# Own rows of the shift first, products next, other rows last, and one difference moved on DVE: a change to a fused attention kernel

## The diff under test

On TensorE a unit used to run: the shift by the rows that are not the head's own (start of the accumulation), the rough scores two units ahead, the shift by the head's own rows after a wait for the first half, then the 24 products of keys and queries. Now it runs: the shift by the head's own rows (start), the 24 products, the rough scores two units ahead, and, after a wait for the products, the shift by the other rows. On DVE the low part of unit 3 of the last step now stands ahead of the product of the query projection with the cosines; for the keys the product now stands, as before, ahead of the low part of unit 0.

```diff
                 n = 4 * g.number + u
                 if own:
-                    pe.wait_ge(shift_begun, n + 1)
-                else:
                     if n == 0:
                         pe.wait_ge(prep.four_k_ready, 1)
...
                     pe.wait_ge(max_ready, n + 1)
                     if not (g.first() and u < 2):
                         pe.wait_ge(pt_split, n - 1)
+                else:
+                    pe.wait_ge(products_ready, n + 1)
                 half = P // 2
                 for h in range(HQ):
                     r = h if own else 1 - h
                     rows = slice(r * half, (r + 1) * half)
                     done = pe.matmul(turned[:, u % 2, h, :, rows], neg_max[rows, u, h:h + 1].to_broadcast([half, P]),
-                                     unit[rows, rows].unsqueeze(1).to_broadcast([half, TPB, half]), start=not own,
-                                     stop=False, skip_group_check=True)
+                                     unit[rows, rows].unsqueeze(1).to_broadcast([half, TPB, half]), start=own,
+                                     stop=not own, skip_group_check=True)
                 if not own:
-                    done.then_inc(shift_begun, 1)
-
-            def turned_score(g, u):
+                    done.then_inc(turned_ready, 1)
+
+            def turned_products(g, u):
...
-                done.then_inc(turned_ready, 1)
+                done.then_inc(products_ready, 1)
...
             def by_heads(g, u):
 
                 if g.there():
-                    shift(g, u, False)
+                    shift(g, u, True)
+                    turned_products(g, u)
                 to = g if u < 2 else g.ahead(1)
                 if to.there():
                     score(to, (u + 2) % 4)
                 if g.there():
-                    shift(g, u, True)
-                    turned_score(g, u)
+                    shift(g, u, False)
...
             def step(g):
                 last, nxt, later = g.ahead(-1), g.ahead(1), g.ahead(2)
                 for u, slot in enumerate(("q", "k")):
+                    if u == 0 and last.there():
+                        probs_lo(last, 3)
                     if later.there():
                         times_cos(later, u, slot)
-                    if u == 0 and last.there():
-                        probs_lo(last, 3)
                     if u == 1 and g.there():
                         probs_lo(g, 0)
```

More of the change, by code:

```diff
@@ L460, in first_attention @@
         max_ready = s.sem("max_ready")
-        shift_begun = s.sem("shift_begun")
+        products_ready = s.sem("products_ready")
         turned_ready = s.sem("turned_ready")
@@ L612, in turned_score @@
                 q = slice(u * P, (u + 1) * P)
-                for i, (of_k, of_q) in enumerate(((rot_hi, rot_hi), (rot_hi, rot_lo), (rot_lo, rot_hi))):
+                for of_k, of_q in ((rot_hi, rot_hi), (rot_hi, rot_lo), (rot_lo, rot_hi)):
                     for j in range(TPB):
@@ L617, in turned_score @@
                             done = pe.matmul(turned[:, u % 2, h, j, :], of_k[rows, par, 1, j * P:(j + 1) * P],
-                                             of_q[rows, par, 0, q], start=False, stop=(i == 2 and j == TPB - 1),
-                                             skip_group_check=True)
-                done.then_inc(turned_ready, 1)
+                                             of_q[rows, par, 0, q], start=False, stop=False, skip_group_check=True)
+                done.then_inc(products_ready, 1)
             def score(g, u):
```

## The program it belongs to

```python
qkv = x @ w_qkv.T                       # x is layer-normed
q, k, v = split into 16 heads of 64
q = q * cos + rotate_half(q) * sin + fenc
k = k * cos + rotate_half(k) * sin + fenc
attn = softmax(einsum('bhid,bhjd->bhij', q, k) * scale)
out = einsum('bhij,bhjd->bhid', attn, v)
x = x + out.reshape(b, n, 1024) @ w_out.T + b_out
x = x + ffn(norm(x)); x = x + chunked_attention(norm(x)); x = x + ffn(norm(x))
```

## Where the time went without the edit

| what | value |
|---|---|
| time, median of 3 runs | 1216.61 us (1215.86 to 1218.3) |
| the profiled execution's time | 1215.4 us |
| its span | 1213.6 us |
| TensorE matmul (PE) busy | 1077.0 us, 89% |
| TensorE weight load (PEld) busy | 804.0 us, 66% |
| VectorE (DVE) busy | 1031.2 us, 85% |
| ScalarE (ACT) busy | 932.7 us, 77% |
| GpSimd (POOL) busy | 799.6 us, 66% |
| 300 to 700 us: PE, DVE, ACT, POOL busy | 386.44, 370.87, 360.36, 343.12 us |

### One profiled run, no edit

How to read it: one execution, slowest core, us unless ns; L and a number is a source line. 1 busy time by engine, 2 the same in 40 slices (tenths; PEclk the granted TensorE clock), 3 DMA queues, 4 the chain that set the end, 5 groups by cost and what they waited for, 6 DMA issues and landing times. The chain is left out here.

```text
span 1213.6 us, 46999 instructions
## 1 busy us (share of the span) xinstructions
PE 1077.0 (89%) x19757; PEld 804.0 (66%) x19757; DVE 1031.2 (85%) x1690; ACT 932.7 (77%) x1283; POOL 799.6 (66%) x699
## 2 busy tenths in 40 slices
PE   1379999999999999999999999999967889989788
PEld 0256777777777777777777777777745756666567
DVE  5589999999999999999999999999858588888673
ACT  2579999989989899899898998989824466666454
POOL 3758988888888888888888888888324112212131
PEclk9889999999999999999999999999979899999989
DMA  6011211112112111111111211211000011111001
GB/s 234 18 36 41 49 39 46 46 38 52 40 41 52 37 48 44 39 49 42 46 46 38 50 42 40 53 37 46 12 3 4 24 37 46 30 32 49 4 18 53
DMA packets 38712, 51.63 MB, mean 43 GB/s; under 512 B 12326, under 2 KB 19656, under 8 KB 38248
## 3 DMA queue, kind: packets, MB, share of 16 engines
q1 hardware_dynamic: 35528, 44.70, 14.1%
q10 hardware_dynamic: 2976, 3.94, 1.0%
HBM read 6.64 MB, written 2.10 MB: 7 GB/s over the span
## 5 line engine op out<-in xcount | busy, mean ns | idle before, releaser
L927 DVE TENSOR_TENSOR ah_pt_lo<-ah_turned,ah_pt_hi 128x1024 f16<-128x1024 f32 x256 | 312.2, 1220 | 37.6 <-ACT ah_pt_hi L745 37.5
L920 DVE TENSOR_REDUCE ah_neg_max<-ah_scores 128x2 bf16<-128x1024 f32 x256 | 310.9, 1214 | 0.0
L738 ACT ACTIVATE ah_turned<-ah_turned 128x1024 f32<-128x1024 f32 x256 | 261.1, 1020 | 25.4 <-PE ah_turned L617 25.4
L745 ACT ACTIVATE ah_pt_hi<-ah_turned 128x1024 f16<-128x1024 f32 x256 | 262.2, 1024 | 8.2
L659 PE MATMUL ah_pv<-ah_v_hi,ah_pt_hi 128*128 128x65 f16 x2048 | 213.9, 195 | 1.2 <-DVE ah_heads_out L935 1.0
L660 PE MATMUL ah_pv<-ah_v_lo,ah_pt_hi 128*128 128x64 f16 x2048 | 212.0, 192 | 0.0
L661 PE MATMUL ah_pv<-ah_v_hi,ah_pt_lo 128*128 128x65 f16 x2048 | 210.9, 193 | 0.0
L659 PEld LDWEIGHTS ah_pv<-ah_v_hi,ah_pt_hi 128*128 128x128 f16 x2048 | 184.7, 97 | 21.7 <-issue 1.3
L528 POOL TENSOR_TENSOR ah_sin_part<-ah_sin_part,aw_sin 128x512 f32<-128x512 f32 x126 | 160.0, 1270 | 54.7 <-DMA ah_sin_part<-ah_qk_full 54.2
L660 PEld LDWEIGHTS ah_pv<-ah_v_lo,ah_pt_hi 128*128 128x128 f16 x2048 | 187.6, 98 | 0.7
L661 PEld LDWEIGHTS ah_pv<-ah_v_hi,ah_pt_lo 128*128 128x128 f16 x2048 | 187.7, 97 | 0.0
(11 more groups left out here) (251 smaller groups left out, 2487.3 us busy)
## 6 DMA issues: line engine op xcount, KB each, us to landing
ah_sin_part<-ah_qk_full SPq DMA_DIRECT2D x512, 64.0 KB, 2.1
b_k_stack<-b_k_hi SPq DMA_DIRECT2D x64, 32.0 KB, 1.9
out_x<-m_x_all SPq DMA_DIRECT2D x8, 256.0 KB, 2.0
m_x_all<-in_x ACTq DMA_DIRECT2D x1, 1792.0 KB, 9.0
b_q_stack<-b_q_hi ACTq DMA_DIRECT2D x56, 32.0 KB, 2.0
p_w_raw<-in_w_a SPq DMA_DIRECT2D x1, 1344.0 KB, 11.2
b_k_stack<-b_k_lo SPq DMA_DIRECT2D x32, 32.0 KB, 2.1
b_q_stack<-b_q_lo SPq DMA_DIRECT2D x32, 32.0 KB, 2.0
```

Of the source, the lines that this page charges most:

```text
L738: act.activation(turned[:, u % 2, :, :, :], turned[:, u % 2, :, :, :], ACT.Exp).then_inc(exp_ready, 1)
L745: act.activation(pt_hi[:, u, :, :, :], turned[:, u % 2, :, :, :], ACT.Copy).then_inc(pt_hi_ready, 1)
L920: dve.tensor_reduce(neg_max[:, u, :], scores[:], AX.X, ALU.max, negate=True).then_inc(max_ready, 1)
L927: dve.tensor_tensor(pt_lo[:, u, :, :, :], turned[:, u % 2, :, :, :], pt_hi[:, u, :, :, :], ALU.subtract).then_inc(pt_split, 1)
```

## Timing with the edit

The kernel now needs 1.2% more time.

The changed kernel takes 1230.22 us (1227.82 to 1231.49) against 1216.23 us before, measured beside it: a ratio of 1.0115, 95% interval 1.0102 to 1.0128. The span of the profiled execution is 1226.0 us against 1213.6 us; between 300 and 700 us every engine is busy for less time than before (TensorE 382.69, DVE 365.77, ScalarE 351.03, GpSimd 338.02 us), so more of each is waiting.

What follows compares the result with a forecast made beforehand. The prediction took a ring through in-order DVE and ScalarE to bound each first-attention step: 1.13 us added less 0.67 us slack leaves 0.46 us, times 64 is 29 us, so 1216.6 + 29 = 1246 us, range 1234 to 1256.

Steps and rivals of the forecast that it cites:

- ring: First attention: DVE from third tile's difference to cosine product, ScalarE's query copy, then to next third tile; bounds 12.73 us step.
- the sign: Whole kernel: the change was forecast to make it slower, with chance 0.90.
- the subtraction 1.13 - 0.67 = 0.46 us: First attention, each step: the moved work's added time less the idle time it uses up, leaving 0.46 us lost.
- The 1.13 us for the difference: DVE, fourth tile's low part ahead of the cosine product: 1.21 us less 0.08 us overlap adds 1.13 us a step.
- The slack of 0.67 us: Idle per step: 0.31 us on DVE before the cosine product plus 0.36 us on ScalarE, all claimed used up.
- the credit: TensorE's new order only shortens waits already counted as used up, so it was given nothing more: 0 us.
- The strongest way to the other side: TensorE is the true limit; half of 38.8 us waits for maxima comes back, about 1198 us; chance of faster 0.06.

## Afterwards

### Why the prediction was wrong in size

The prediction calls a unit of 128 queries a tile and DVE's low part of a unit its difference. It said: the moved difference adds 1.13 us a step to a ring that has 0.67 us of slack, TensorE's new order adds or saves nothing, so 0.46 us a step or 29 us are lost.

The main cause of the measured loss of 14 us: the change has two parts that pull in opposite directions, and they nearly add. The difference of the fourth unit moved ahead of the query's cosine product costs 44 to 46 us (1215.4 to 1261.1 us with this part alone; 1186.3 us without it to 1230.2 us with it under TensorE's new order). TensorE's new order gains 29 to 31 us (1215.4 to 1186.3 us alone; 1261.1 to 1230.2 us with the move). Together this is the measured 14 us. That the change came out slower, as forecast, rests on the one being larger than the other, which the prediction did not weigh: in this the sign is partly luck.

**The ring was right for the changed kernel.** The prediction said that a step is bound by a ring: ScalarE's high part of the third tile, DVE's work up to the cosine product of the query projection, ScalarE's copy of that projection, which waits for the product, and ScalarE's exponentials up to the next third tile. In the changed kernel this ring is closed, with under 0.1 us at each handover, in 12.95 us a step. In the kernel before it did not bound the step by itself: at both of its gaps it waited for TensorE, on DVE for the query projection and on ScalarE for the third unit's turned scores. And it is the copy's wait that carries the cost: with both parts kept and only the copy put ahead of the product the kernel took 1184.3 us against 1230.2 us, though the moved difference stood where it was. The Trainium skill, "PSUM — Partial Sum Buffer", section "PSUM bank collisions raise a hardware error", says why the two need an order at all: two engines, even two readers, may not use a bank in the same quadrant at the same time. No run here shows a collision.

**The first step that failed is the subtraction 1.13 - 0.67 = 0.46 us.** The 1.13 us for the difference was right: it starts 1.13 us before the cosine product in the changed kernel (507.78 to 508.91). The slack of 0.67 us, read as two printed idle times (0.31 us on DVE before the cosine product, 0.36 us on ScalarE before the third unit's exponential), was 0.91 us with both parts in. The legs of a step between ScalarE's copy of the query projection and DVE's addition to the output (`m_x_all`), in the kernel before, with TensorE's new order alone, with both parts (the changed kernel) and with the moved difference alone:

| leg of the step, us | before | order alone | both | move alone |
|---|---|---|---|---|
| query copy to output addition | 10.76 | 10.31 | 10.31 | 10.68 |
| output addition to query copy | 1.97 | 1.97 | 2.64 | 2.78 |
| step | 12.73 | 12.28 | 12.95 | 13.46 |

(Starts of these operations in the timelines; with the new order alone for example 508.21 - 497.90 = 10.31.) From the kernel before, and last from the changed one:

```profile
500.81 0.60 ACT L753 ACTIVATE ah_qk_full<-ah_side 128x512 f32<-128x512 f32 x1 [0.78 <-PE ah_side L146]
...
511.57 0.28 DVE L946 TENSOR_TENSOR m_x_all<-ah_side,m_x_all 128x128 f32<-128x128 f32 x1
...
518.98 0.59 ACT L766 ACTIVATE ah_v_full<-ah_side 128x512 f32<-128x512 f32 x1
```

```profile
519.98 0.28 DVE L945 TENSOR_TENSOR m_x_all<-ah_side,m_x_all 128x128 f32<-128x128 f32 x1
```

The 0.36 us for which ScalarE waited for the third unit's turned scores was worth 10.76 - 10.31 = 0.45 us, and the 0.31 us for which DVE waited for the query projection were worth 1.13 - (2.64 - 1.97) = 0.46 us with the new order. The main reason is that operations without a wait overlap: on ScalarE the value copy is 0.59 us long, but when it is not followed by a wait the exponential starts 0.47 us after it (503.34 to 503.81 under the new order alone; 0.95 us in the kernel before, 518.98 to 519.93). An idle time is printed from the end of one operation to the start of the next and leaves this overlap out, so closing the gap gives back the idle time and about 0.1 us more. The overlap is 0.12 us here on ScalarE and 0.08 us on DVE (in the changed kernel the head outputs end at 507.44 + 0.42 = 507.86 and the difference starts at 507.78). The Trainium skill, "Perfetto Trace Analysis", section "Optimizing Scalar/DVE Operations", names what overlaps: the write-acknowledgement half of an instruction's latency runs beside the next instruction. The traces agree that neighbours overlap, but do not show what part of an instruction it is. Another 0.05 us on DVE came from the reciprocal, which now follows the output addition by 0.20 instead of 0.25 us. With 0.45 and 0.46 us the sum is 1.13 - 0.91 = 0.22 us a step, the measured one. With the moved difference alone the same gaps gave back less, 1.13 - (2.78 - 1.97) = 0.32 us and 10.76 - 10.68 = 0.08 us, and the step grew by 0.73 us: how much slack there is depends on what TensorE does.

**The second step that failed is the credit.** The prediction said that ScalarE's 0.36 us would go because ScalarE falls behind, and that TensorE's new order is worth nothing more. With the move alone 0.28 of the 0.36 us were still there: what feeds the turned scores falls behind with ScalarE. The new TensorE order alone removed the wait, and took 29 us off the kernel, where the prediction had put nothing. The two errors hide each other in the sum: it asks only that the wait goes, not by whom. A reader of that prediction would have dropped the part that gains 29 us along with the one that costs 44.

**Why the new order gains.** In the kernel before, the third unit, put together from its timeline:

```profile
504.63 1.21 DVE L920 TENSOR_REDUCE ah_neg_max<-ah_scores 128x2 bf16<-128x1024 f32 x1
...
505.65 0.28 PE L601 MATMUL ah_turned<-ah_unit,ah_neg_max 64*128 64x256 bf16 x2
...
505.99 0.39 PE L631 MATMUL ah_scores<-ah_rot_hi 64*128 64x512 f16 x2
506.21 0.29 PE L601 MATMUL ah_turned<-ah_unit,ah_neg_max 64*128 64x256 bf16 x2
...
506.32 0.40 PE L617 MATMUL ah_turned<-ah_rot_hi 64*128 64x128 f16 x8
...
506.76 0.40 PE L617 MATMUL ah_turned<-ah_rot_hi,ah_rot_lo 64*128 64x128 f16 x8
```

The scores wait for the maximum of the fourth unit (until 505.84) and start at 505.99, and the products stand behind them; from the first half of the shift to the last product are 1.51 us. With the new order alone, from the timeline:

```profile
502.46 0.28 PE L601 MATMUL ah_turned<-ah_unit,ah_neg_max 64*128 64x256 bf16 x2
502.58 0.39 PE L617 MATMUL ah_turned<-ah_rot_hi 64*128 64x128 f16 x8
...
503.25 0.38 PE L630 MATMUL ah_scores<-ah_rot_hi 64*128 64x512 f16 x2
...
503.48 0.28 PE L601 MATMUL ah_turned<-ah_unit,ah_neg_max 64*128 64x256 bf16 x2
```

From the first half of the shift to the end of the last it is 1.30 us, with no wait for a maximum inside, and it begins 4.56 us after the query copy instead of 4.84 us, probably because the units in front of it have lost the same waits. Neither half of the new order does this. With the scores behind the products but the two halves of the shift side by side the kernel took 1210.0 us, since each unit then waits 0.25 us for the first half to finish, its drain. With the rows in the new order but the scores in front it took 1243.6 us, since the scores then waited for the maximum in front of everything (31.8 us from 300 to 700 us) and the last half waited for the products with nothing between them (28.5 us). What gains, by these three runs, is that the products stand in front of the score's wait while the scores fill the drain before the last half. How the 29 us divide between the two was not settled.

**The strongest way to the other side**, TensorE as the true limit and half of the 38.8 us of waits for maxima won back, for 1198 us (by that sum 1197), was not the outcome. But it held what the forecast missed: in the kernel before, TensorE's waits for maxima stood on the path of the step, through the third unit's turned scores, and the order alone brought 29 us. With that order alone, and with both parts and the copy first, the step is 12.28 and 12.25 us and the matmuls are busy for 391 of the 400 us from 300 to 700 us; whether TensorE is the limit there was not tested.

### What to carry to other kernels

When a change has two parts, cost each against the ring by itself before adding: ask of each idle time which part removes it, and whether what the engine waits for would come later too if the engine fell behind. Take the slack of a ring of in-order engines from starts to starts and not from printed idle times, which here left out 0.09 and 0.15 us at two waits, together half of the 0.46 us a step that was forecast. Where two readers share a buffer and must take turns, let the one go first that stands on the ring: here that alone turned 1230 us into 1184 us.

### What the runs showed of the hardware

A half of the shift that waits for earlier matmuls into the same banks held TensorE's weight load up by 0.24 to 0.25 us each time where nothing stood between them: 31.8 us in 126 waits with the two halves side by side (1210.0 us), 28.5 us in 121 behind the products (1243.6 us, with the scores in front), both from 300 to 700 us. With the scores between (1186.3 us) the weight load still waited, 17.9 us in 99 waits or 0.18 us each, but the matmuls had work: the half started 0.23 us after the scores (503.25 to 503.48), and in the kernel before matmuls of the same 512 columns follow one another without a wait by 0.22 us (the query projection, 512.13 to 512.35). With the halves side by side the matmuls were busy for 391.71 of those 400 us, and with the scores between for 391.09 us: the busy time of pipelined matmuls did not show the gap that went with 24 us of the kernel's time.
